# Loading three batches' attention outputs earlier, and regrouping the second gate stage around the last batch

### What does this kernel compute?

```python
x = x + 0.5 * ffn(layernorm(x))          # x: 4 batches x 1024 tokens x 128
x = x + attn(layernorm(x))               # 16 heads of width 8, causal softmax, then y @ Wc
x = x + 0.5 * ffn(layernorm(x))

def ffn(x):                              # 8 experts, 128 x 128 each
    gate = x @ gate_w.T + gate_b
    idx = top_k(gate, 2)
    counts = how often each expert was chosen, over all 4096 tokens
    return (relu(einsum("bsd,ehd->bseh", x, expert_w) + expert_b) * counts[e]).sum(e) / (4096 * 2)
```

### What was edited?

The four loads of a batch's outputs (two halves of outputs and reciprocals) are issued in groups 11, 12 and 13 for batches 0, 1 and 2, into buffers of their own; the slots of their products in the last group move forward, and all three batches are divided at its start. The front of batch 2 now stands ahead of batch 3's output products on TensorE and ahead of its division on VectorE. Batch 3's gates go to another bank, and the two best experts are chosen in two steps: for batches 0 to 2, then for batch 3.

```diff
--- before.py
+++ after.py
@@ -109,7 +109,7 @@
 
 
 
-OUTPUT_SLOTS = ((9, 11), (20, 22), (31, 33))
+OUTPUT_SLOTS = ((5, 9), (13, 17), (21, 25))
 
 
 
@@ -197,8 +197,9 @@
         st_ps = bank[2:5]
         work = bank[5:8]
         qk_ps = [bank[i][:] for i in (2, 3, 4)]
-        gate_ps = bank[4]
+
         turned_ps = [bank[2], bank[7]]
+        gate_ps = {0: [bank[4]] * B, 2: [bank[4]] * (B - 1) + [bank[3]]}
         xnt_ps = bank[0:2]
         v_ps = bank[6:8]
         w_prod_ps = {"q": bank[7][:, 0:CH // 2], "k": bank[7][:, CH // 2:CH], "v": bank[7][:, 0:C]}
@@ -265,8 +266,12 @@
 
 
 
-        free_r = (N_GROUP - 3) % N_RING
-        y_t, rec_t = [y_sb[free_r][:, p * CH:(p + 1) * CH] for p in range(2)], acc
+
+
+        y_t = [[xnt_all[:, b * T + p * CH:b * T + (p + 1) * CH] for p in range(2)] for b in range(B)]
+        ews_flat = ews[:].rearrange("p e c -> p (e c)")
+        rec_t = [[acc[p][:] for p in range(2)], [ews_flat[:, p * CH:(p + 1) * CH] for p in range(2)],
+                 [xnt[p][:] for p in range(2)], [acc[p][:] for p in range(2)]]
 
         parts_dram = nc.dram_tensor("parts_dram", [B, 2, 3, 2, L, T], BF16, kind="Internal").ap()
         y_dram = nc.dram_tensor("y_dram", [N_GROUP, HG, DH, T], F32, kind="Internal").ap()
@@ -340,13 +345,13 @@
         ident_cast = sem("ident_cast")
         m_loaded = sem("m_loaded")
 
-        y_loaded = sem2("y_loaded")
+        y_loaded = [[sem(f"y_loaded{b}_{p}") for p in range(2)] for b in range(B)]
         y_norm = sem2("y_norm")
         attn_ready = sem2("attn_ready")
         attn_added = sem2("attn_added")
 
         start_at_one = []
-        for pair in (v_ready, v_used, y_loaded, y_norm, y_written, attn_ready, attn_added):
+        for pair in (v_ready, v_used, y_norm, y_written, attn_ready, attn_added):
             start_at_one += pair
         for by_front in (tp_ready, xnt_ready, xnt_saved, gates_ready):
             for several in by_front.values():
@@ -453,19 +458,13 @@
             def load_outputs(it):
 
                 for p in range(2):
-                    reached(sp, attn_ready[p], it)
-                    sp.dma_start(y_t[p], y_rows[it, :, p * CH:(p + 1) * CH]).then_inc(y_loaded[p], 16)
-                    reached(sp, y_norm[p], it)
-                    sp.dma_start(rec_t[p][:], rec_rows[it:it + 1, :, p * CH:(p + 1) * CH].rearrange(
-                        "a h t -> h a t").broadcast_to([H, DH, CH])).then_inc(y_loaded[p], 16)
+                    sp.dma_start(y_t[it][p], y_rows[it, :, p * CH:(p + 1) * CH]).then_inc(y_loaded[it][p], 16)
+                    sp.dma_start(rec_t[it][p], rec_rows[it:it + 1, :, p * CH:(p + 1) * CH].rearrange(
+                        "a h t -> h a t").broadcast_to([H, DH, CH])).then_inc(y_loaded[it][p], 16)
 
             def group(n, r, first=False):
                 r_next, r_after = (r + 1) % N_RING, (r + 2) % N_RING
                 last = N_GROUP - 1 - n if isinstance(n, int) else N_GROUP
-                if last == 0:
-                    outputs_written((B - 1) * G)
-                    reached(sp, y_written[free_r], 16 * HG * len(range(free_r, N_GROUP, N_RING)))
-                    load_outputs(0)
                 if last >= 2:
                     if n > 0:
                         sp.wait_ge(st_ready, S_INDEX["slot", n - 1, N_SLOT - 1] + 1)
@@ -478,9 +477,10 @@
                     store_reciprocals(n - 1)
                 if last >= 1:
                     load_maxima(n + 1, r_next, 1)
-                if last == 0:
-                    for it in range(1, B - 1):
-                        load_outputs(it)
+                if 1 < last < B + 1:
+
+                    outputs_written(n)
+                    load_outputs(B - last)
 
 
             for p in range(2):
@@ -498,6 +498,7 @@
             store_y(N_GROUP - 1, (N_GROUP - 1) % N_RING)
             store_reciprocals(N_GROUP - 1)
             outputs_written(N_GROUP)
+            sp.wait_ge(attn_added[1], 2)
             load_outputs(B - 1)
 
             for c in range(2 * PAIRS):
@@ -781,8 +782,8 @@
             for h in range(2):
                 copy_outputs(N_GROUP - 1, (N_GROUP - 1) % N_RING, (N_GROUP - 1) // N_RING, h)
 
-            front(2, 0, B - 2)
-            front(2, B - 2, B)
+            front(2, 0, B - 1)
+            front(2, B - 1, B)
 
 
         @block.vector
@@ -826,22 +827,35 @@
                 for p in range(2):
                     normalize(0, it, p)
 
-            def add_gate_biases(f):
+            def add_gate_biases(f, tiles):
+                some = tiles.stop - tiles.start
                 for p in range(2):
-                    reached(v, gates_ready[f][p], PAIRS)
-                link(nc.vector.tensor_tensor(gates[:], gate_ps[:, 0:N_TILE * E].rearrange("p (t e) -> p t e", e=E),
-                                             gb[:].rearrange("p (a e) -> p a e", a=1).broadcast_to([P, N_TILE, E]),
-                                             ALU.add))
-
-            def one_hot_of_best(values, hot):
-
-                wide = best[:].broadcast_to([P, N_TILE, E])
-                ranks = rank[:].rearrange("p (a e) -> p a e", a=1).broadcast_to([P, N_TILE, E])
-                link(nc.vector.tensor_reduce(best[:], values, AX.X, ALU.max))
+                    reached(v, gates_ready[f][p], tiles.stop // (2 * TPC))
+                link(nc.vector.tensor_tensor(
+                    gates[:, tiles, :],
+                    gate_ps[f][tiles.start // KT][:, tiles.start * E:tiles.stop * E].rearrange("p (t e) -> p t e", e=E),
+                    gb[:].rearrange("p (a e) -> p a e", a=1).broadcast_to([P, some, E]), ALU.add))
+
+            def one_hot_of_best(values, hot, tiles):
+
+                some = tiles.stop - tiles.start
+                top = best[:, tiles, :]
+                wide = top.broadcast_to([P, some, E])
+                ranks = rank[:].rearrange("p (a e) -> p a e", a=1).broadcast_to([P, some, E])
+                link(nc.vector.tensor_reduce(top, values, AX.X, ALU.max))
                 link(nc.vector.tensor_tensor(hot, values, wide, ALU.is_equal))
                 link(nc.vector.tensor_tensor(hot, hot, ranks, ALU.mult))
-                link(nc.vector.tensor_reduce(best[:], hot, AX.X, ALU.max))
+                link(nc.vector.tensor_reduce(top, hot, AX.X, ALU.max))
                 link(nc.vector.tensor_tensor(hot, hot, wide, ALU.is_equal))
+
+            def best_two(f, tiles):
+
+                add_gate_biases(f, tiles)
+                one_hot_of_best(gates[:, tiles, :], first[:, tiles, :], tiles)
+                link(nc.vector.scalar_tensor_tensor(out=gate_tmp[:, tiles, :], in0=first[:, tiles, :], scalar=-BIG,
+                                                    in1=gates[:, tiles, :], op0=ALU.mult, op1=ALU.add))
+                one_hot_of_best(gate_tmp[:, tiles, :], second[:, tiles, :], tiles)
+                link(nc.vector.tensor_tensor(first[:, tiles, :], first[:, tiles, :], second[:, tiles, :], ALU.add))
 
             def spread_biases():
 
@@ -860,11 +874,6 @@
                         in1=ew[:, some, :], op0=ALU.mult, op1=ALU.add))
 
             def expert_weights(f):
-                one_hot_of_best(gates[:], first[:])
-                link(nc.vector.scalar_tensor_tensor(out=gate_tmp[:], in0=first[:], scalar=-BIG, in1=gates[:],
-                                                    op0=ALU.mult, op1=ALU.add))
-                one_hot_of_best(gate_tmp[:], second[:])
-                link(nc.vector.tensor_tensor(first[:], first[:], second[:], ALU.add))
                 nc.vector.tensor_reduce(counts[:], first[:].rearrange("p t e -> p e t"), AX.X,
                                         ALU.add).then_inc(cnt_ready[f], 1)
 
@@ -946,7 +955,7 @@
                 nc.vector.tensor_copy(up[n][:, 1, :, DHE + 1:DH:2], even).then_inc(rot_w, 1)
             v.wait_ge(consts, 10)
             spread_biases()
-            add_gate_biases(0)
+            best_two(0, slice(0, N_TILE))
             expert_weights(0)
             experts(0)
 
@@ -992,8 +1001,8 @@
             def divide_outputs(it):
 
                 for p in range(2):
-                    reached(v, y_loaded[p], 32 * (it + 1))
-                    nc.vector.tensor_tensor(y_t[p], y_t[p], rec_t[p][:], ALU.mult).then_inc(y_norm[p], 1)
+                    v.wait_ge(y_loaded[it][p], 32)
+                    nc.vector.tensor_tensor(y_t[it][p], y_t[it][p], rec_t[it][p], ALU.mult).then_inc(y_norm[p], 1)
 
             def add_outputs(it, banks):
 
@@ -1018,9 +1027,10 @@
                 if last:
                     for it in range(B - 1):
                         divide_outputs(it)
+                    for it in range(B - 1):
+                        add_outputs(it, work)
                         if it == 0:
                             invert(n - 1)
-                        add_outputs(it, work)
 
             def invert(n):
                 v.wait_ge(den_loaded, 16 * HG * (n + 1))
@@ -1035,16 +1045,18 @@
 
 
             v.wait_ge(means_ready[2], B - 1)
```

(24 more changed lines are left out.)

### What did one profiled run look like?

One profiled execution on the slowest core, in us unless ns is written; L12 is line 12 of the kernel. 1 busy time (PEld: TensorE's weight loads), 2 busy tenths in 40 slices (PEclk: granted clock), 3 DMA queues, 4 the chain that ended last, 5 costly groups with the idle time before them and its releaser, 6 DMA issues.

```text
span 646.5 us, 14100 instructions
## 1 busy us (share of the span) xinstructions
PE 594.3 (92%) x5320; PEld 273.5 (42%) x5320; DVE 538.6 (83%) x1137; ACT 394.5 (61%) x783; POOL 190.3 (29%) x310
## 2 busy tenths in 40 slices
PE   1989998979999999999999999999999988559995
PEld 0445444633444444444444444444444343324442
DVE  6667987799899999999999999999999446545775
ACT  1700136830588888988988888898898946230000
POOL 4203585960122222222222222222222214100121
PEclk9979999985699999999999999999999988978999
DMA  9200000548201211211111121121110231200111
GB/s 281 57 1 1 1 1 0 124 119 224 75 25 39 60 37 29 60 46 25 54 53 37 37 60 41 26 60 46 27 52 12 69 110 39 70 0 16 34 32 49
DMA packets 28741, 34.40 MB, mean 53 GB/s; under 512 B 9985, under 2 KB 19969, under 8 KB 28673
## 3 DMA queue, kind: packets, MB, share of 16 engines
q1 hardware_dynamic: 28672, 33.50, 18.9%
HBM read 22.11 MB, written 10.75 MB: 51 GB/s over the span
## 4 chain that ended last, share of the span: by engine, by line
PE 77%; SPq 7%; DVE 6%; DMA 4%; ACT 2%; issue 2%; POOL 1%; POOLq 0%; DVEq 0%; ACTq 0%
PE banks L1230 24%; PE banks L1212 18%; PE banks L1118 18%; PE banks L1198 9%; SPq L398 3%; SPq L407 2%; PE banks L1194 2%; PE banks L1068 2%; PE banks L1061 1%; DMA acc<-rec_dram 1%; PE banks L1241 1%; PE banks L1181 1%; DVE pmax L981 1%; DVE stats L802 1%; DMA den<-y_sb 1%
## 5 line engine op out<-in xcount | busy, mean ns | idle before, releaser
L981 DVE TENSOR_REDUCE pmax<-banks 128x1 f32<-128x512 f32 (+2 forms) x576 | 350.0, 680 | 12.1 <-PE banks L1198 11.9
L768 ACT ACTIVATE prob<-banks 128x512 f32<-128x512 f32 x576 | 312.1, 606 | 57.8 <-PE banks L1212 51.0
L1198 PE MATMUL banks<-stack_k,stack_q 48*128 48x128 bf16 (+2 forms) x1280 | 195.4, 272 | 1.4 <-DVE pmax L981 1.4
L1212 PE MATMUL banks<-stack_q,stack_k 50*128 50x512 bf16 (+3 forms) x768 | 190.4, 332 | 0.9 <-DMA stack_q<-m_parts 0.7
L1230 PE MATMUL banks<-prob,v_st 128*32 128x256 f32 (+2 forms) x2304 | 184.9, 393 | 0.5 <-POOL prob L633 0.5
L633 POOL TENSOR_SCALAR_AFFINE_SELECT prob<-prob 128x512 f32<-128x512 f32 x128 | 80.2, 645 | 212.3 <-ACT prob L768 212.2
L1118 PE MATMUL banks<-ews,xnt_all 128*128 128x512 f32 x256 | 113.9, 607 | 2.8 <-DVE ews L878 2.8
L1212 PEld LDWEIGHTS banks<-stack_q,stack_k 50*128 50x128 bf16 x768 | 56.7, 94 | 131.2 <-ACT prob L768 109.2
L1198 PEld LDWEIGHTS banks<-stack_k,stack_q 48*128 48x128 bf16 x1280 | 87.5, 96 | 22.2 <-DVE pmax L981 13.0
L1118 PEld LDWEIGHTS banks<-ews,xnt_all 128*128 128x128 f32 x256 | 49.7, 195 | 64.7 <-issue 63.3
L921 DVE SCALAR_TENSOR_TENSOR x_sb<-banks,x_sb 128x512 f32<-128x512 f32 x64 | 43.8, 684 | 32.2 <-PE banks L1118 32.2
(11 more groups left out here) (102 smaller groups left out, 393.4 us busy)
## 6 DMA issues: line engine op xcount, KB each, us to landing
stack_q<-parts_dram SPq DMA_DIRECT2D x32, 96.0 KB
stack_k<-parts_dram SPq DMA_DIRECT2D x32, 96.0 KB
parts_dram<-parts SPq DMA_DIRECT2D x3, 768.0 KB, 5.9
parts_dram<-parts SPq DMA_DIRECT2D x9, 256.0 KB, 6.3
x_sb<-x SPq DMA_DIRECT2D x4, 512.0 KB, 6.1
stack_q<-parts_dram SPq DMA_DIRECT2D x32, 64.0 KB
stack_k<-parts_dram SPq DMA_DIRECT2D x32, 64.0 KB
y_dram<-y_sb SPq DMA_DIRECT2D x64, 32.0 KB
```

Source lines behind the costliest of these rows:

```text
L768: nc.scalar.activation(prob[:, s % N_PBUF, :], st_ps[index % N_RING][:], ACT.Exp, scale=SCALE).then_inc(exp_done, 1)
L981: ins = nc.vector.tensor_reduce(pmax[:, j, qt:pieces[-1][0] + 1:step, c:c + 1], work[w][:].rearrange("p (a t) -> p a t", t=tiles * P), AX. ...
L1198: ins = nc.tensor.matmul(work[w][:, col:col + tiles * P], stack_q[r][rows, j // 2, qt * P:(qt + 1) * P], stack_k[r][rows, j // 2, k0 * P:( ...
L1212: ins = nc.tensor.matmul(st_ps[index % N_RING][:, col:col + w], stack_k[r][rows, j // 2, kt * P:(kt + 1) * P], stack_q[r][rows, j // 2, q: ...
```

### What were the times without the change?

| what | value |
|---|---|
| median of 3 runs | 650.51 us (648.52 to 652.36) |
| the profiled execution | 648.27 us, span 646.5 us |
| TensorE, VectorE, ScalarE busy | 92%, 83%, 61% of the span |
| chain from the last group's output copy to the division of batch 3 | 544.20 to 558.23 us |
| gates of the first two batches turned | until 555.71 us |
| gates of the last two batches turned | until 574.55 us |
| second expert products | from 582.94 to 639.91 us |
| reciprocals of the last group to DRAM, by the chain of waits | 1.94 us |
| issue of one batch's four output loads on the queue of SyncE | 550.93 to 553.11 us |
| granted TensorE clock, 519 to 527 us | 1.00 |
| granted TensorE clock, 527 to 535 us | 0.79 |
| granted TensorE clock, 535 to 545 us | 1.00 |

### Did it help?

New time over old: 0.9919, so faster.

The changed kernel takes 646.17 us (median of 9 runs, 644.18 to 648.59) against 650.91 us before (9 runs, 648.52 to 652.98): the ratio is 0.9919, with a 95% interval from 0.9901 to 0.9938. It is faster by 4.7 us, about half of the 9.1 us forecast, and the time lies above the range.

What follows compares the result with a forecast made beforehand. The last group was to stay bound by TensorE. About 4.5 us there and 4.6 us net in the tail (-2.3 + 5.3 + 2.6 - 1.0) summed to 9.1 us, giving 641.4 us, range 637.5 to 645.5.

Steps and rivals of the forecast that it cites:

- The last group: the step that failed: Last attention group: loads three groups earlier remove TensorE's 2.94 us wait and about 1.7 us of slower clock, about 4.5 us.
- last output products end later behind longer early fronts: Tail: two more early front chunks make the output products end near 561.8 instead of 559.4, about 2.3 us lost.
- two late chunks instead of four: Tail, behind the last output products: two front chunks left, estimated at 5.1 us, a gain of 5.3 us.
- choice of experts on 64 columns instead of 256: Tail: thirteen steps at 0.26 us instead of 0.456, 3.3 us on the path instead of 5.9, gaining 2.6 us.
- choice for the first three batches ends after the gates: Tail: this choice, 5.1 us, starts only after the last normalisation and ends about 1 us after the gates.
- The mis-sized term: Tail: the late front of two chunks instead of four, estimated at 5.1 us, a gain of 5.3 us.
- The fear that the loads in groups 11 to 13 would hold up the groups: Early loads and waits for reciprocals hold up three groups, adding 12.4 us, giving 653.8 us; chance of slower 0.03.

### Why the forecast of faster held and its size did not

**What set the outcome.** The change gains 4.7 us (650.91 to 646.17): 1.7 us in the last attention group and 2.7 us in the tail, by the two traces. The forecast was 9.1 us, 4.5 from the group and 4.6 from the tail. The larger part of what is missing was earned and given back inside the last group: VectorE's divisions, now all at its start, slowed two short GpSimd steps that TensorE waits for, and 3.25 us of the group were lost with that.

**The last group: the step that failed.** The forecast took TensorE's 2.94 us wait for the second batch's divided outputs and the slower clock behind it (0.79 granted on average over 8 us), expected both to go, 4.5 us, and put the price of dividing all three batches at the start of the group at nothing. The wait and that half clock went. But with all outputs loaded ahead, VectorE starts six divisions at the very moment when the row maxima of the last group are ready. These divisions multiply two SBUF tiles, and GpSimd's two small steps on the maxima (a cast and a subtraction, which split them into two bf16 parts) ran beside them at 0.79 and 0.54 us instead of 0.20 and 0.22. TensorE stood 1.81 us instead of 0.91, and behind that its clock fell to half, 1.2 GHz, until shortly after 520 us. With the divisions held back behind those two steps, and everything else as changed, the steps took 0.20 and 0.22 us, the wait was 0.90 us, the clock stayed full, and the last group took 31.65 us instead of 34.90; the kernel took 643.75 us, 2.4 us less by the medians. Against the 36.57 us of before, 31.65 is a gain of 4.9 us: by these traces the early loads are worth what was forecast, and 3.25 us of it was lost to the neighbour engine.

The Trainium skill says in "SBUF — State Buffer", "Who interferes with whom", that a VectorE instruction with two SBUF inputs contends with a GpSimd instruction that reads SBUF, and that a reduction on VectorE does not. The changed kernel's trace agrees on the first: 0.79 us for the cast beside the divisions. On the second it fits: none of the other 31 casts takes more than 0.20 us, and 18 of them run wholly beside a reduction; but those reductions read PSUM, so a reduction from SBUF is not tested here.

**The tail, term by term.** Differences from the two traces, from the last value products on. The early fronts are those ahead of batch 3's output products, the late front is what stands behind them; a batch has two chunks:

| term | forecast | measured |
|---|---|---|
| last output products end later behind longer early fronts | +2.3 us | +2.0 us |
| inverse deviations of the last batch | not in the sum | +1.7 us |
| two late chunks instead of four | -5.3 us | -3.8 us |
| choice of experts on 64 columns instead of 256 | -2.6 us | -2.6 us |
| choice for the first three batches ends after the gates | +1.0 us | 0 |
| sum | -4.6 us | -2.7 us |

**The missing term.** GpSimd raises the last batch's variances to the power -0.5 in 1.64 us. Before, VectorE normalised batch 2 in that time. The new order normalises batch 2 earlier, and VectorE stands for 1.74 us; the forecast had no term for it. With that step left out (batch 3 normalised by batch 2's values) the gap vanished and the tail took 35.65 us instead of 37.16.

**The mis-sized term.** The late front was put at 5.1 us and took 6.54 (569.81 to 576.35). TensorE had waited 6.45 us ahead of it and ran the transposes and nearly all of the gate products at half clock, until about 575 us; its two gate products, of two passes each, took 3.39 us together. Before, the clock rose within the four chunks, near 570 us: their first gate product took 1.88 us, the later ones 1.02 to 1.19. Halving the work took away the part that had run at full clock. This is read from the traces; no run tested it by itself.

**What held.** The longer early fronts cost nearly what was forecast (2.0 us for 2.3), and the choice on 64 columns took 0.26 us a step as estimated. That the choice for the first three batches cost nothing is the other side of the mis-sized term: it ended at 575.74 us, 0.6 us ahead of the gates, because they came 1.4 us later than forecast; with a late front of 5.1 us it would have ended about 0.8 us behind them, near the 1.0 us of the forecast. The fear that the loads in groups 11 to 13 would hold up the groups did not come true: between the transfers of two groups' sums, which follow the groups' ends (`den<-y_sb` on SyncE's queue, 201.22 and 498.71 us after, 197.65 and 495.09 before), both kernels took the same time within 0.1 us.

**What stays open.** With the early loads alone and the tail in its old order the kernel took 646.97 us, 4.5 us less than before (651.43 us beside these runs), while its last group and tail are only 1.9 us shorter than in the trace of before. But the trace of before is of an execution of 648.27 us, below its median, and that of the loads alone of one of 650.53 us, above its median; so they need not show what the medians compare. With the tail regrouped alone, and so the old loads, the last group took 37.7 us and not 36.6, behind a wait of 3.41 us; so the old order can take longer than the trace of before shows. That covers about 1.1 us; the rest was not traced. With the tail alone the kernel took 649.71 us, 1.7 us less and not clear of none, so by whole times its 2.7 us are not shown, and the two parts alone gain more than the 4.7 us of both together.

### What carries over to other kernels?

When work is moved earlier, look at what the other engines do at the new place: elementwise work on two SBUF tiles made short GpSimd steps beside it two to four times as long, which matters when TensorE waits for that step. Before an order is changed, list what the old order covered by chance, here 1.7 us of GpSimd behind a normalisation. Price a short stage behind a long wait from rows that show such a stage, and not by a share of a longer one: the late front of two chunks ran mostly at half clock in the four traces that have it, behind waits of 4.7 to 6.5 us.

### What did the hardware show that was not expected?

- At the start of the last group, a wait of TensorE of 0.90 or 0.91 us left the granted clock at 1.00 in all three traces that had it (before, divisions held back, tail alone), and one of 1.81 us was followed by half clock in all three that had it (changed, loads alone, no inverse deviations for batch 3). The loss in clock, estimated at 3.25 - 0.9 = about 2.3 us, was more than twice the 0.9 us by which the wait grew. The length of the wait does not decide it alone: a gap of 1.74 us ahead of the early fronts was followed at once by half clock before, in the changed kernel and with the divisions held back, and left the clock at 1.00 with the tail alone and without the inverse deviations; with the loads alone it fell some 2 us later.
- After the stage ahead of the attention groups the clock rose at different times in executions of code that the change leaves alone: the stretch from 175 to 180 us has a granted clock of 1.00 in the trace of before, 0.73 in that with the divisions held back, and 0.50 in the other four. The last reduction of the maxima ended between 506.5 and 512.8 us in the six traces. That spread is larger than the whole effect, so stretches are compared here from one fixed event to the next.
- GpSimd needs 1.64 us for the power on 128 x 8 elements, where VectorE adds or compares 128 x 64 elements in 0.23 us.
- The divisions are slowed as well: the first two took 1.22 us together beside the two short steps, the next two 1.73 us beside the masks, which took 2.12 us instead of 1.22.
